# Sheaf pass of a graph kernel: ScalarE's and VectorE's order in a batch, and TensorE's loads of tile numbers

### Which function is being tuned?

```python
xf = x_transformed.reshape(n, D * H)
xi, xj = xf[col], xf[row]
Fve = _householder(_mlp(concat(xi, xj), ...))      # relu between two products, 6 numbers an edge, then QR's Q (4 x 4)
Fue = _householder(_mlp(concat(xj, xi), ...))
msg = einsum('eka,ekb,ebh->eah', Fve, Fue, xj.reshape(-1, D, H))
msg = msg * (dis[col] * dis[row])[:, None, None]
agg = segment_sum(msg.reshape(-1, D * H), col, num_segments=n)
```

### What was edited?

On ScalarE `heat` moves from behind `rectify` to ahead of `turn` in a batch. On TensorE `join` loads the batch's sixteen tile numbers in one go, ahead of its waits, and not four ahead of each group; `add_up` loads its eight slots in one go. On VectorE the two additions of the sums move from ahead of the first half's products to behind them.

```diff
@@ -1579,12 +1579,13 @@
             def batch(s, i, left=SB):
                 if left > 5:
                     place_indices(s + 5, i)
+                if left > 1:
+                    heat(s + 1, i)
                 if left > 3:
                     turn(s + 3, i)
                 if left > 2:
                     rectify(s + 2, i)
                 if left > 1:
-                    heat(s + 1, i)
                     root(s + 1, i)
                 if left > 2:
                     put(s + 2, i)
@@ -1617,11 +1618,11 @@
         @block.tensor
         def _(pe):
             def join(s, i):
+                tiles = tiles_of_steps(nc, mem, PE_ENGINE, i * (SB * B) + s * B, B)
                 pe.wait_ge(*upto(turn_made, 2 * (s + 1), i, 2))
                 pe.wait_ge(*upto(rectified, s + 1, i))
                 pe.wait_ge(*gathered(s, i))
                 for g in range(GB):
-                    tiles = tiles_of_steps(nc, mem, PE_ENGINE, i * (SB * B) + s * B + GROUP * g)
                     first = (s % BR) * B + GROUP * g
                     source = rows[:, first * TROW:(first + GROUP) * TROW].rearrange("p (u w) -> p u w", u=GROUP)[:, :, C:TROW]
                     nc.tensor.matmul(pre_ps[:, g * GROUP * K2:(g + 1) * GROUP * K2], mem.ident[:, :], source, start=True, stop=False,
@@ -1630,7 +1631,7 @@
                         step = GROUP * g + u
                         for part in range(SPLIT):
                             ins = nc.tensor.matmul(pre_ps[:, step * K2:(step + 1) * K2], turned_hot[:, s % 2, step * P:(step + 1) * P],
-                                                   dst_split[:, bass.ds(tiles[u] * (SPLIT * K2) + part * K2, K2)], start=False,
+                                                   dst_split[:, bass.ds(tiles[step] * (SPLIT * K2) + part * K2, K2)], start=False,
                                                    stop=True, skip_group_check=True)
                 ins.then_inc(joined.sem, 1)
 
@@ -1657,23 +1658,20 @@
                                         skip_group_check=True)
 
             def add_up(s, h, i):
+                _, slots = nc.values_load_multi_w_load_instructions(
+                    mem.start_row[0:1, bass.ds(i * (SB * B) + s * B + HB * h, HB)], engines=[PE_ENGINE], min_val=0,
+                    max_val=HB - 1, skip_runtime_bounds_check_because="of eight steps the last is seven tiles on at most")
                 if h == 0:
                     pe.wait_ge(*upto(hot_made, GB * (s + 1), i, GB))
-                for bank in (h,):
-                    for g in range(2 * h, 2 * h + 2):
-                        _, slots = nc.values_load_multi_w_load_instructions(
-                            mem.start_row[0:1, bass.ds(i * (SB * B) + s * B + GROUP * g, GROUP)], engines=[PE_ENGINE], min_val=0,
-                            max_val=HB - 1, skip_runtime_bounds_check_because="of eight steps the last is seven tiles on at most")
-                        if g == 2 * h:
-                            pe.wait_ge(*upto(added, 2 * s + h + 3, i, 2))
-                            clear(bank)
-                            pe.wait_ge(*upto(message_ready, 2 * BR + 2 * s + h + 1, i, 2))
-                        for u in range(GROUP):
-                            step = GROUP * g + u
-                            ins = nc.tensor.matmul(sum_ps[bank][:, bass.ds(slots[u] * C, C)], onehot[s % 2][:, step, :],
-                                                   messages[s % 2][:, step * C:(step + 1) * C], start=False, stop=True,
-                                                   skip_group_check=True)
-                    ins.then_inc(used.sem, 1)
+                pe.wait_ge(*upto(added, 2 * s + h + 3, i, 2))
+                clear(h)
+                pe.wait_ge(*upto(message_ready, 2 * BR + 2 * s + h + 1, i, 2))
+                for u in range(HB):
+                    step = HB * h + u
+                    ins = nc.tensor.matmul(sum_ps[h][:, bass.ds(slots[u] * C, C)], onehot[s % 2][:, step, :],
+                                           messages[s % 2][:, step * C:(step + 1) * C], start=False, stop=True,
+                                           skip_group_check=True)
+                ins.then_inc(used.sem, 1)
 
             def batch(s, i, left=SB):
                 if left > 2:
@@ -1713,10 +1711,6 @@
                 nc.vector.tensor_tensor(columns, columns, sum_ps[h][:, :], ALU.add).then_inc(added.sem, 1)
 
             def behind(s, i, link):
-
-                for h in range(2):
-                    add(s - 1, h, i)
-                    yield
                 for h in range(2):
                     first = (s % BR) * B + h * HB
                     x = rows[:, first * TROW:(first + HB) * TROW].rearrange("p (u w) -> p u w", u=HB)
@@ -1731,6 +1725,10 @@
                                                 bc(m, 3, H), ALU.mult).then_inc(*link.next())
                         multiplied = link.n
                         yield
+                    if h == 0:
+                        for done in range(2):
+                            add(s - 1, done, i)
+                            yield
                     dve.wait_ge(*link.upto(multiplied))
                     nc.vector.tensor_tensor(low_parts[:, 0, :], low_parts[:, 0, :], high_parts[:, 0, :], ALU.add).then_inc(*link.next())
                     nc.vector.tensor_tensor(high_parts[:, 1, :], low_parts[:, 1, :], high_parts[:, 1, :], ALU.add).then_inc(*link.next())
```

### What does the profiler show before the change?

How to read it: one execution, slowest core, us unless ns; L and a number is a source line. 1 busy time by engine, 2 the same in 40 slices (tenths; PEclk the granted TensorE clock), 3 DMA queues, 4 the chain that set the end, 5 groups by cost and what they waited for, 6 DMA issues and landing times. The chain is left out here.

```text
span 17888.8 us, 225731 instructions
## 1 busy us (share of the span) xinstructions
PE 9434.0 (53%) x45163; PEld 8145.1 (46%) x45164; DVE 7717.3 (43%) x32010; ACT 2411.5 (13%) x5584; POOL 11793.4 (66%) x12407
## 2 busy tenths in 40 slices
PE   2333334333368888754444533333533336777776
PEld 1333333333357777644444433333433334666665
DVE  6333334333333333246666333333233333777777
ACT  0000000000012222210000100000100001555554
POOL 1777775777747777337777477776577772766664
PEclk9555555555567778655555555555555555555555
DMA  2111122111132222201111211112111112222223
GB/s 75 39 26 26 26 25 81 26 26 26 26 31 39 39 39 39 20 22 26 26 26 26 22 26 26 26 26 24 24 26 26 26 26 21 62 59 58 58 58 42
DMA packets 614844, 614.66 MB, mean 34 GB/s; under 512 B 314031, under 2 KB 374612, under 8 KB 614518
## 3 DMA queue, kind: packets, MB, share of 16 engines
q0 software_dynamic: 396752, 438.90, 15.3%
q1 hardware_dynamic: 217766, 171.81, 3.3%
HBM read 531.95 MB, written 77.83 MB: 34 GB/s over the span
## 5 line engine op out<-in xcount | busy, mean ns | idle before, releaser
L550 POOL DMA_INDIRECT gin_rows<-node_table,gin_index_now x5280 | 5017.3, 950 | 2461.2 <-issue 1602.4
L675 PE MATMUL gin_ps<-gin_rows,gin_onehot 128*128 128x64 f32 x10560 | 2593.5, 427 | 3966.8 <-DMA gin_rows<-node_table,gin_index_now 3966.8
L675 PEld LDWEIGHTS gin_ps<-gin_rows,gin_onehot 128*128 128x128 f32 x10560 | 2350.2, 327 | 4227.0 <-DMA gin_rows<-node_table,gin_index_now 3689.6
L550 POOL DMA_INDIRECT rel_rows<-relation_table,rel_index_now x3520 | 3343.7, 950 | 1332.3 <-issue 1068.0
L675 PE MATMUL rel_ps<-rel_rows,rel_onehot 128*128 128x64 f32 x7040 | 1726.0, 427 | 2757.2 <-DMA rel_rows<-relation_table,rel_index_now 2757.2
L675 PEld LDWEIGHTS rel_ps<-rel_rows,rel_onehot 128*128 128x128 f32 x7040 | 1567.0, 328 | 2916.2 <-DMA rel_rows<-relation_table,rel_index_now 2181.0
L601 DVE TENSOR_TENSOR acc<-acc,gin_ps 128x64 f32 x5280 | 1141.1, 216 | 3844.5 <-PE gin_ps L675 3844.2
L1515 POOL DMA_INDIRECT sheaf_rows<-sheaf_table,sheaf_index_now x1760 | 1696.1, 964 | 816.0 <-issue 524.6
L550 POOL DMA_INDIRECT msgp_rows<-message_table,msgp_index_now x1764 | 1667.3, 945 | 706.3 <-issue 519.3
L601 DVE TENSOR_TENSOR acc<-acc,rel_ps 128x64 f32 x3520 | 758.7, 216 | 2964.6 <-PE rel_ps L675 2964.3
L612 DVE TENSOR_SCALAR gin_onehot<-iota,gin_drel_now,gin_weight_now 128x128 f32<-128x128 f32 x5280 | 1850.2, 362 | 0.2 <-issue 0.2
(11 more groups left out here) (324 smaller groups left out, 13885.6 us busy)
## 6 DMA issues: line engine op xcount, KB each, us to landing
gin_rows<-node_table,gin_index_now POOLq DMA_INDIRECT x5280
rel_rows<-relation_table,rel_index_now POOLq DMA_INDIRECT x3520
sheaf_places<-places SPq DMA_DIRECT2D x110, 512.0 KB
relation_table<-rel_table SPq DMA_DIRECT2D x52, 1024.0 KB, 4.2
msgp_features<-in_features SPq DMA_DIRECT2D x1764, 16.0 KB
msgp_rows<-message_table,msgp_index_now POOLq DMA_INDIRECT x1764
sheaf_rows<-sheaf_table,sheaf_index_now POOLq DMA_INDIRECT x1760
node_table<-mlp_staged SPq DMA_DIRECT2D x52, 128.0 KB, 2.0
```

What stands on the lines that cost most here:

```text
L550: nc.gpsimd.indirect_dma_start(out=rows[:, slot * width:(slot + 1) * width], out_offset=None, in_=table, in_offset=bass.IndirectOffsetOnAx ...
L675: ins = nc.tensor.matmul(ps[j % RING][:, u * C:(u + 1) * C], onehot[:, slot, :], rows[:, slot * C:(slot + 1) * C], start=True, stop=True)
```

### How long did it take before?

| what | value |
|---|---|
| time of the profiled execution / its span | 17890.59 us / 17888.8 us |
| busy share of the span: PE, DVE, ACT, POOL | 53%, 43%, 13%, 66% |
| sheaf pass: first and last one-hot of ScalarE | 15257.2 to 17763.1 us |
| TensorE's granted clock in the last slices | 0.5 of full speed |
| 16000 to 17000 us: ScalarE waits for `join` before `hidden` (L1561) | 338.2 us in 43 batches |
| the same: VectorE waits for the root before its reciprocal (L1819) | 120.7 us in 44 batches |
| the same: VectorE waits for TensorE's sums before adding (L1713) | 75.8 us in 43 batches |
| the same: GpSimd waits for a batch's messages (L1742) | 127.5 us in 43 batches (73.8 + 53.7) |
| the same: TensorE idle before `join`'s row products (L1627), by issue | 40.7 us in 94 waits |

### Faster or slower?

The kernel now needs 1.5% less time.

The kernel takes 17614.59 us after the change (median of four runs, 17612.5 to 17616.38), 17888.77 us before on the same chip: a ratio of 0.9847, 95% interval 0.983 to 0.9864, or 274.2 us less. The forecast was 17670 us, between 17600 and 17780.

A forecast was written before the change was run, and what follows sets the result against it. No engine is full; a loop across engines bounds the sheaf pass at 22.73 us a batch. Falling to 20.75 us saves 1.98 us in each of 110 batches, 218 us, giving 17670 us, between 17600 and 17780.

The forecast's parts named there:

- a ring: Loop across engines in a sheaf-pass batch: one-hots 7.2, `turn` 4.25, rectify and root 0.9, reciprocal to message 4.3, `add_up` 3.7: about 20.4 us.
- The loads at once and the later additions: TensorE's loads save little, its own way being about 20.2 us; VectorE's later additions remove a wait of about 1.9 us.
- The way to a slower kernel: Loads holding TensorE's queue 0.3 us each put 4.8 us ahead of `join`: some 24 us a batch, about 18030 us; slower 0.04.
- the next bound: GpSimd: sixteen gathers of 963 ns and 0.3 us issue each, 20.2 us a batch, 20.5 or so with waits.
- three loops near 20.4 us: Loops in the sheaf pass, said to hinder each other a little: 20.75 us a batch, 1.98 us saved in each of 110.
- the case that everything met its bound of 20.3 us: Sheaf pass with everything at its bound of 20.3 us: 17620 us in all.

### Why was the prediction right, and which step missed?

The kernel fell from 17888.77 to 17614.59 us, a ratio of 0.9847, because ScalarE's new order replaces TensorE's `join` by the shorter `turn` in the loop that every batch of the sheaf pass waits for. With that order alone put into the kernel before, the ratio was 0.9846, the whole gain; with everything but that order, 0.9926.

**The loop.** The prediction read the batch of 22.73 us as a ring: sums, `join`, rectify, one-hots, root, reciprocal to messages, sums. It put `turn` (4.25 us) in the place of `join` (6.6 us) and got 20.4 us. After the change one batch inside the loop body takes 20.28 us, with each link within 0.2 us of the forecast. In a kernel that gathers 12 of 16 steps' rows, so that GpSimd has time to spare, shortening `turn` by 1.6 us took 162 us off the time, 1.5 us for each of the 110 batches: `turn` is in the ring. With the new order and the old TensorE loads `join` was done 4.7 us before ScalarE needed it: it is not.

**The loads at once and the later additions.** The prediction gave both next to nothing in the new order. That held: ratios of 0.9847 with them and 0.9846 without. They are not worthless by themselves. In the old order, where `join` is still in the ring, the two together brought 130 us; `join` then took 5.4 us where it had taken 6.8, which would account for it, but the additions were not tried alone. Gains of parts that shorten or remove the same link don't add up. The way to a slower kernel, loads that hold TensorE's queue for 0.3 us each ahead of `join`, did not come: inside a loop body the sixteen loads, which stand behind the sums, left no idle time in front of `join`.

**GpSimd.** The prediction named it as the next bound, at 20.2 to 20.5 us a batch. After the change it gathers without a pause: 962 ns and 0.305 us sixteen times are 20.27 us, level with the ring of 20.28 us. It did not set the pace: with 12 gathers of 16 the kernel took 0.9834 of the time before, the same within the intervals, and in the kernel after `join` waited for rows only in the first three batches. But with all 16 and `turn` shortened by 1.6 us the kernel took 0.9862, no gain at all, and `join` waited for the rows in nearly every batch (67.6 us from 16000 to 17000 us). "DMA: Bandwidth & Descriptors" of the Trainium skill, in "Issuing engine by pattern", gives indirect DMAs to GpSimd; the trace agrees so far that all 1760 of these gathers stand on that engine's queue.

**The step that missed.** The prediction said that three loops near 20.4 us "hinder each other a little", took 20.75 us a batch, and so 218 us for 110 batches. Three sizes in that were off.

- Nothing hindered. Inside a loop body the ring ran at its own 20.28 us: from the fourth batch on the last gather of a batch ended 3.5 us or more before `join` began, and VectorE and TensorE had slack (they waited 2.3 us ahead of the reciprocal and 1.7 us ahead of the turning-back, on average).
- 22.73 us was a batch inside the loop body, not the average. Every tenth batch the loop turns and TensorE pauses ahead of `join`, 2.79 us in one such turn before. Before the change that pause and the longer `join` behind it lay in the ring and cost some 4.2 us a turn; after it TensorE's slack takes up a part, and 2.1 us are left. So the averages were 23.15 and 20.49 us, and the gain 2.66 us a batch and not 1.98.
- Not all 110 batches gain. From the end of the first batch's messages to the end of the 104th's the pass takes 2380.5 us before and 2108.3 us after, which is 272 of the 274 us; the last six batches take 122.0 us before and 121.0 us after. Why those gain nothing was not tried.

The prediction also gave 17620 us for the case that everything met its bound of 20.3 us, and 17614.59 came. That it is so close is in part luck: it left out the gain at the turns, some 22 us, and the last six batches without gain, some 14 us, and the two pull opposite ways.

**What occupancy would have said.** "Perfetto Trace Analysis" of the Trainium skill, in "Identifying the Most-Contended Engine", advises to optimize the engine with the highest occupancy first, with matmul time as a poor measure of how close TensorE is to its limit. The same page of the Trainium skill, in "Optimization Strategy", then looks for the gaps on that engine and for what blocks it there. In the sheaf pass before, the engines' busy time from 16000 to 17000 us was

```profile
16000.00:17000.00 1000.00, 785.34 (x4481) 661.45 (x4481) 776.41 (x2114) 568.03 (x1297) 665.59 (x692) 0.50 0.23 58
```

(us busy of PE, PEld, DVE, ACT and POOL, then the granted clock, the DMA share and GB/s). ScalarE, with 568 us, was the least busy of them. What leads to it is a wait: VectorE, with 776 us, waited longest for ScalarE's root (120.7 us in 44 batches), and ScalarE's order was worth the whole gain. So this trace bears out the look for what blocks a gap more than the rank by busy time. The clock did not enter: in that stretch it was granted at 0.50, 1.2 GHz, before and after.

### What carries over to other kernels?

Where no engine is full, write the ring down: from one event back to the same event a batch later, with the length of each link. Work that may run beside a long link belongs beside it, whichever engine is busiest, and what it is worth is the difference of the links, up to the next engine that is full. Take a batch's time as an average over whole loop bodies, and try the parts of a change one by one, since their gains may be the same gain.

### What did the runs show of the hardware beyond that?

Turning a loop body of ten unrolled batches costs each of three engines its own pause without a releaser: before, in one turn, 2.25 us on ScalarE, 2.39 us on VectorE and 2.79 us on TensorE. Only TensorE's showed in the time of a batch; VectorE still waited 6.13 us for ScalarE's root at its next reciprocal, and ScalarE 9.49 us for `join` at its next `rectify`.

Loading numbers into TensorE's registers left idle time where only a group's twelve products (about 1.2 us) stood ahead of the loads: 0.31 us for four numbers ahead of a group of `join`, 0.48 us for four ahead of the clearing, and 0.81 us for eight. That the loads cause it is read from this growth with their number. Sixteen loaded behind the sums (sixteen products, 3.67 us) left none in front of `join`, and the first two groups' products then ran closer together (0.53 us for twelve by the profile, 1.15 in the last group).

A gather's profiled end is not its landing. With all 16 gathers and a shorter `turn`, so that GpSimd was the bound, the last gather of a batch ended at 18.41 and `join` began at 20.02, 1.6 us later:

```profile
16517.46 0.95 POOL L1515 DMA_INDIRECT sheaf_rows<-sheaf_table,sheaf_index_now  x1 [0.30 <-issue]
...
16520.02 0.80 PE L1629 MATMUL sheaf_pre_ps<-sheaf_rows,ident 128*128 128x128 f32 x2 [1.47 <-DMA sheaf_rows<-sheaf_table,sheaf_index_now]
```

That agrees with "Perfetto Trace Analysis" of the Trainium skill, "Per-instruction lifecycle", by which the profile ends such a DMA when the last descriptor is written.
